# Layer 1 of a four-layer kernel: expert chunks issued two to a state, B and C rows through TensorE, and the sums moved to GpSimd and VectorE

**Profile.** How to read it: one execution, slowest core, us unless ns; L and a number is a source line. 1 busy time by engine, 2 the same in 40 slices (tenths; PEclk the granted TensorE clock), 3 DMA queues, 4 the chain that set the end, 5 groups by cost and what they waited for, 6 DMA issues and landing times.

```text
span 2127.3 us, 24038 instructions
## 1 busy us (share of the span) xinstructions
PE 1622.4 (76%) x8656; PEld 793.8 (37%) x8656; DVE 1178.6 (55%) x2372; ACT 1016.8 (48%) x1658; POOL 215.1 (10%) x152
## 2 busy tenths in 40 slices
PE   5877878877779889888886767777687577686886
PEld 2444445444445445444443222322222322221442
DVE  4676696659665564755763423223222777674532
ACT  4666665666404223132235767666575023332576
POOL 1241151322100000000000000000000000000003
PEclk8988999988879999999997767667566568876899
DMA  4322232225121001010033301203010022021002
GB/s 168 89 61 60 50 89 62 54 48 179 36 79 46 16 17 45 1 47 15 2 105 115 94 29 45 64 16 100 15 52 23 26 76 58 29 57 54 1 2 65
DMA packets 91621, 116.30 MB, mean 55 GB/s; under 512 B 10096, under 2 KB 71536, under 8 KB 91120
## 3 DMA queue, kind: packets, MB, share of 16 engines
q1 hardware_dynamic: 89808, 110.05, 18.1%
q0 software_dynamic: 1696, 4.72, 0.7%
HBM read 83.27 MB, written 31.46 MB: 54 GB/s over the span
## 4 chain that ended last, share of the span: by engine, by line
PE 39%; DVE 18%; ACT 10%; issue 3%; DMA 1%; SPq 1%; POOL 0%; DVEq 0%; POOLq 0%; ACTq 0%
PE ps L1158 8%; PE ps L865 5%; DVE neg_max L1913 4%; PE ps L876 4%; PE ps L864 4%; ACT scratch L1507 3%; ACT ps L1489 2%; PE ps L1071 2%; PE ps L1022 2%; DVE gated L1684 2%; DVE hidden L1688 2%; ACT tanh L1388 1%; DVE mixture_sum L1710 1%; PE ps L1126 1%; ACT weights_even L1507 1%
## 5 line engine op out<-in xcount | busy, mean ns | idle before, releaser
L1507 ACT ACTIVATE scratch<-ps 128x1024 f32<-128x1024 f32 x272 | 274.3, 1020 | 235.4 <-PE ps L1132 61.6
L1913 DVE TENSOR_REDUCE neg_max<-ps 128x2 f32<-128x1024 f32 (+2 forms) x224 | 232.1, 1067 | 101.4 <-PE ps L1071 100.1
L887 PE MATMUL ps<-xnt,weights_even 128*128 128x512 f32 x256 | 153.0, 729 | 109.3 <-ACT hidden L1371 61.4
L1158 PE MATMUL ps<-scratch,values 128*32 128x512 f32 (+3 forms) x1280 | 186.1, 667 | 11.2 <-ACT scratch L1507 5.6
L1388 ACT ACTIVATE tanh<-ps 128x512 f32<-128x512 f32 x88 | 52.5, 597 | 285.4 <-PE ps L865 285.4
L1489 ACT ACTIVATE ps<-ps 128x512 f32<-128x512 f32 x256 | 150.8, 589 | 59.8 <-PE ps L1117 59.8
L1774 DVE TENSOR_TENSOR_SCAN scratch<-scratch 128x512 f32<-128x512 f32 x128 | 157.4, 1268 | 0.2 <-ACT scratch L1460 0.2
L1684 DVE SCALAR_TENSOR_TENSOR gated<-tanh,ps 128x512 f32<-128x512 f32 x88 | 60.3, 686 | 156.4 <-ACT tanh L1388 156.4
L1926 DVE COPY head_out<-ps 128x512 f32<-128x512 f32 x48 | 33.0, 688 | 190.8 <-PE ps L1158 190.5
L887 PEld LDWEIGHTS ps<-xnt,weights_even 128*128 128x128 f32 x256 | 53.6, 223 | 190.4 <-ACT hidden L1371 80.9
L864 PE MATMUL ps<-xnt,weights_odd 128*128 128x512 f32 x176 | 107.0, 692 | 12.9 <-DVE hidden L1688 8.7
(11 more groups left out here) (316 smaller groups left out, 2917.7 us busy)
## 6 DMA issues: line engine op xcount, KB each, us to landing
scratch<-state_rows SPq DMA_DIRECT2D x64, 512.0 KB, 4.8
scratch<-parts_scratch SPq DMA_DIRECT2D x288, 96.0 KB, 2.3
parts_scratch<-weights_even SPq DMA_DIRECT2D x168, 128.0 KB, 2.4
weights_odd<-in_l SPq DMA_DIRECT2D x8, 519.5 KB, 6.5
weights_even<-in_l SPq DMA_DIRECT2D x1, 4096.0 KB, 16.0
weights_odd<-in_l SPq DMA_DIRECT2D x1, 4096.0 KB, 15.0
parts_scratch<-gated SPq DMA_DIRECT2D x15, 128.0 KB, 2.4
slots_scratch<-head_out SPq DMA_DIRECT2D x5, 256.0 KB, 5.2
```

The lines of the kernel that those rows point to most:

```text
L887: pe.matmul(ps[:, up_bank(0, n), :], W(0, "w1")[:, P * f:P * (f + 1)], tokens(n // NF[0]), start=True, stop=True).then_inc(q[0, "up_ready" ...
L1158: mm = pe.matmul(ps[32 * i:32 * i + 32, PV, q0:q0 + n], lhs, buf[:, slot, col:col + n], start=first_, stop=True, skip_group_check=True)
L1507: act.activation(dst, src, ACT.Exp).then_inc(q[l, "exp_done"], 1)
L1913: ins = dve.tensor_reduce(dst, ps[:, base:base + 2, col:col + n], AX.X, ALU.max, negate=True)
```

**Starting point.**

| | before |
|---|---|
| time, median of three | 2130.77 us (2128.14 to 2136.76) |
| profiled execution | 2129.06 us, its span 2127.3 us |
| TensorE busy | 1622.4 us (76%), 8656 products |
| VectorE busy | 1178.6 us (55%) |
| ScalarE busy | 1016.8 us (48%) |
| GpSimd busy | 215.1 us (10%) |
| first layer | scans from 46.8 us to 578 us of the span |
| scan of 128x512, VectorE | 157.4 us for 128, mean 1268 ns |
| expert sum of 128x128 in the second layer, VectorE | mean 344 ns |

**Task.**

```python
def _selective_scan(x, dt, A, Bm, Cm, D):
    def step(h, inp):
        x_t, dt_t, B_t, C_t = inp
        dA = jnp.exp(dt_t[:, :, None] * A[None, :, :])
        dB = dt_t[:, :, None] * B_t[:, None, :]
        h = dA * h + dB * x_t[:, :, None]
        y = jnp.einsum('bds,bs->bd', h, C_t) + D * x_t
        return (h, y)
...
xc = conv of x_part over 4 tokens + conv_b; x_conv = silu(xc)
dt = softplus(x_conv @ dt_w.T + dt_b); Bm = x_conv @ B_w.T + B_b; Cm = x_conv @ C_w.T + C_b
y = _selective_scan(x_conv, dt, A, Bm, Cm, D) * silu(z); s = y @ out_w.T + out_b
...
h = gelu(einsum('btd,edf->ebtf', xn, w1) + b1); y = einsum('ebtf,efd->ebtd', h, w2) + b2
g = silu(einsum('ebtd,bte->btd', y, comb))
...
x = x + s * g          # then three layers of attention and experts
```

**Modification.**

- Schedule: two expert chunks go with every state, where four went with every second one; their banks are UP and PV. The head and tail tables are laid out anew, and the second layer's first projection stands behind the last state.
- B and C rows: they are split into three bf16 parts, stacked on 96 partitions (two steps of ScalarE and VectorE each, b1 to b3), and TensorE makes each row on all partitions in PSUM by a product with a 0/1 selector. The two rows of a state have two pairs of banks. The copies through DRAM are gone.
- State sum: GpSimd adds both halves in SBUF, where the skip term D x was put by ScalarE; TensorE's additions are gone. hc has two buffers instead of three.
- Expert sums: VectorE scales and adds each finished expert from PSUM into an SBUF sum, behind the next state; ScalarE's scaling and TensorE's additions are gone.
- The second layer's weights come in two transfers instead of nine.

```diff
+    sel = np.zeros((P, 2 * NST, P), f)
+    for n in range(2 * NST):
+        sel[[n, 2 * NST + n, 4 * NST + n], n] = 1
...
-HEAD0_AT = {0: (("hx", 0),), 1: (("hx", 1),), 2: (("hx", 2),), 3: (("hx", 3),), 4: (("cv", 0), ("hz", 0)), 5: (("cv", 1),),
-            6: (("xv", 0),), 7: (("gate", 0), ("zs", 0)), 8: (("ge", 0), ("dt", 0)), 9: (("dt", 1), ("cw", 0)),
-            10: (("br", 0), ("mb0", 0)), 12: (("hl", 0),), 13: (("ds", 0),)}
-TAIL0_AT = {0: ("yg",), 1: ("op",), 2: ("cb",), 4: ("nm",), 5: ("tr",)}
-HEAD0_FIRST = [("hx", c) for c in range(4)] + [("cv", 0), ("cv", 1), ("gate", 0), ("hz", 0), ("xv", 0), ("zs", 0),
-               ("dt", 0), ("dt", 1), ("br", 0), ("ge", 0), ("hl", 0), ("cw", 0), ("ds", 0)]
+HEAD0_AT = {0: (("hx", 0),), 2: (("hx", 1),), 3: (("hx", 2),), 4: (("hx", 3),), 5: (("hz", 0),), 6: (("cv", 0), ("zs", 0)),
+            7: (("cv", 1),), 8: (("xv", 0), ("gate", 0)), 9: (("dt", 0),), 10: (("dt", 1), ("ge", 0)), 11: (("br", 0), ("cw", 0)),
+            12: (("mb0", 0), ("hl", 0), ("b1", 0)), 13: (("mb1", 0), ("b2", 0), ("ds", 0), ("y0", 0)), 14: (("b3", 0),)}
+TAIL0_AT = {0: ("yg",), 1: ("op",), 3: ("cb",), 4: ("nm",), 5: ("tr",)}
+HEAD0_FIRST = [("hx", c) for c in range(4)] + [("cv", 0), ("cv", 1), ("hz", 0), ("gate", 0), ("xv", 0),
+               ("dt", 0), ("dt", 1), ("br", 0), ("b1", 0), ("b2", 0), ("hl", 0), ("b3", 0), ("zs", 0), ("ds", 0), ("ge", 0), ("y0", 0)]
 HEAD0_USES = 9
 
 
@@ -415,34 +420,20 @@
             n = NST * b + s
             out.append(("s", 0, b, n))
             if n == 0:
-                out += [("mb0", 0, 0, 0), ("mb1", 0, 0, 0)]
+                out += [("cw", 0, 0, 0), ("mb0", 0, 0, 0), ("mb1", 0, 0, 0)]
+            if s % 2 == 0 and n:
+                out.append(("sc", 0, (n // 2 - 1) // E0, n // 2 - 1))
+            out.append(("f" if n + 1 < STATES else "fl", 0, (n + 1) // NST, n + 1))
             if s % 2 == 0 and n + 2 < STATES:
                 out.append(("da", 0, (n + 2) // NST, n + 2))
             if b:
                 out += [(what, 0, b - 1, 0) for what in TAIL0_AT.get(s, ())]
-                if s == 3:
-                    out.append(("mb1", 0, b, 0))
-            if s % 2 == 1 and s < 15:
-                out.append(("sc", 0, n // 2 // E0, n // 2))
-            elif s % 2 == 1:
-                out.append(("sc", 0, b, n // 2))
+            if b and s == 1:
+                out.append(("tg", 0, b - 1, 0))
             if b + 1 < NB:
                 out += [(what, 0, b + 1, k) for what, k in HEAD0_AT.get(s, ())]
-            m = n // 2 + 1
-            if s % 2 == 0 and m < EXPERTS:
-                out.append(("f", 0, m // E0, m))
-            elif s % 2 == 0 and m == EXPERTS:
-                out.append(("fl", 0, b, 0))
-            if b and s == 0:
-                out.append(("ac", 0, b - 1, n // 2 - 1))
-                out.append(("tg", 0, b - 1, 0))
-            elif s % 2 == 0 and s > 3:
-                out.append(("ac", 0, b, n // 2 - 1))
-                if s == 4:
-                    out.insert(len(out) - 1, ("ac", 0, b, n // 2 - 2))
-            if b == NB - 1 and s == 14:
-                out.append(follow[0])
-    out += [("ac", 0, b, EXPERTS - 1)] + follow[1:2] + [("tg", 0, b, 0), ("yg", 0, b, 0), ("op", 0, b, 0)] + follow[2:3] + [("cb", 0, b, 0)] + follow[3:4]
+    out += [follow[0], ("sc", 0, b, EXPERTS - 1), follow[1], ("tg", 0, b, 0), ("yg", 0, b, 0), ("op", 0, b, 0)]
+    out += follow[2:3] + [("cb", 0, b, 0)] + follow[3:4]
     out += [("nm", 0, b, 0), ("tr", 0, b, 0)]
...
-            return (2, UP)[f % 2] if l == 0 else UP
-
-        def mixture_of(l, b):
-            return ps[:, PV, :].rearrange("p (j d) -> p j d", j=TB) if l == 0 else faccs[b % 2][:, :, :]
+            return (UP, PV)[f % 2] if l == 0 else UP
 
         def head_bank(b, k):
-            return (0, 1, 2, 3, 0, 1, 3, 0, 1)[k] if b == 0 else 3
+            return (0, 1, 2, 3, 0, 1, 2, 3, 0)[k] if b == 0 else MI
...
-            def expert_up(m):
-                for n in range(4 * m, 4 * m + 4):
+            def expert_up(k):
+                for n in range(PER_STATE * k, PER_STATE * (k + 1)):
                     if n >= 2:
                         pe.wait_ge(q[0, "hidden_ready"], n)
                     f = n % NF[0]
                     pe.matmul(ps[:, up_bank(0, n), :], W(0, "w1")[:, P * f:P * (f + 1)], tokens(n // NF[0]),
                               start=True, stop=True).then_inc(q[0, "up_ready"], 1)
 
-            def expert_down(m):
-                if m:
-                    pe.wait_ge(q[0, "y_free"], m + 1)
-                for n in range(4 * m, 4 * m + 4):
+            def expert_down(k):
+                for n in range(PER_STATE * k, PER_STATE * (k + 1)):
+                    if n and n % 4 == 0:
+                        pe.wait_ge(q[0, "y_free"], n // 4 + 1)
                     pe.wait_ge(q[0, "hidden_ready"], n + 2)
                     f = n % NF[0]
                     for j in range(TB):
...
-            def skipped(b):
-                pe.wait_ge(q[0, "xconv_ready"], b + 1)
-                if b:
-                    pe.wait_ge(q[0, "yg_ready"], b)
-                pe.matmul(ps[:, 0, :], diag[:, 2 * KC, :], xconv[:, 0, :], start=True, stop=True,
-                          skip_group_check=True).then_inc(q[0, "y_begun"], 1)
-
-            def added(n):
-                pe.wait_ge(q[0, "hc_ready"], 2 * n + 1)
-                pe.matmul(ps[:, 0, :], eye, hc[n % 3][:, 0, :], start=False, stop=True, skip_group_check=True)\
-                  .then_inc(q[0, "state_added"], 1)
+            def state_rows(n):
+                pe.wait_ge(q[0, "bcs_ready"], n // NST + 1)
+                if n >= 2:
+                    pe.wait_ge(q[0, "hc_ready"], 2 * (n - 1))
+                for k in range(2):
+                    mm = pe.matmul(ps[:, 2 * (n % 2) + k, :], sel[0:6 * NST, n % NST + NST * k, :],
+                                   bcs[n // NST % 2][0:6 * NST, :], start=True, stop=True)
+                mm.then_inc(q[0, "bc_rows"], 1)
...
-            def expert_added(m):
-                pe.wait_ge(q[0, "y_free"], m + 2)
-                pe.matmul(ps[:, PV, :], eye, qk[:, m % 2, :], start=False, stop=True, skip_group_check=True)\
-                  .then_inc(q[0, "expert_added"], 1)
-
             def biases_mixed(l, b):
                 n = NE[l]
                 pe.wait_ge(q[l, "cwt_ready"], start[l, "cwt_ready"] + b + 1)
-                if l == 0 and b:
-                    pe.wait_ge(q[l, "combined"], b)
                 for j in range(TB):
-                    mm = pe.matmul(ps[:, MI if l else PV, P * j:P * (j + 1)], cwt[0:n, P * j:P * (j + 1)], W(l, "b2")[0:n, :],
+                    mm = pe.matmul(ps[:, MI, P * j:P * (j + 1)], cwt[0:n, P * j:P * (j + 1)], W(l, "b2")[0:n, :],
                                    start=(j == 0), stop=True, skip_group_check=True)
                 mm.then_inc(q[l, "bias_ready"], 1)
...
                     elif what == "s":
-                        if n:
-                            if n % NST == 1:
-                                if b == 0:
-                                    pe.wait_ge(*head_read[1])
-                                skipped(b)
-                            added(n - 1)
-                    elif what == "yg" and b == NB - 1:
-                        added(STATES - 1)
+                        if n == 0:
+                            pe.wait_ge(s_sel, 16)
+                            pe.wait_ge(q[0, "head_seen"], HEAD0_USES)
+                            state_rows(0)
+                        if n + 1 < STATES:
+                            state_rows(n + 1)
                     elif what == "mb0":
                         pe.wait_ge(*mi_read)
                         weights_turned(l, b)
-                        mi_read = (q[l, "cwt_ready"], start[l, "cwt_ready"] + b + 1)
                     elif what == "mb1":
                         biases_mixed(l, b)
-                    elif what == "ac":
-                        expert_added(n)
+                        mi_read = (q[l, "bias_seen"], start[l, "bias_seen"] + b + 1)
...
-            def expert_hidden(m):
-                for n in range(4 * m, 4 * m + 4):
+            def expert_hidden(k):
+                for n in range(PER_STATE * k, PER_STATE * (k + 1)):
...
-            def expert_scaled(m):
-                b, e = m // E0, m % E0
-                act.wait_ge(q[0, "y_ready"], 4 * m + 5)
-                act.wait_ge(q[0, "cw_ready"], b + 1)
-                if m >= 2:
-                    act.wait_ge(q[0, "expert_added"], m - 1)
-                for j in range(TB):
-                    ins = act.activation(qk[:, m % 2, P * j:P * (j + 1)], ps[:, YB, P * j:P * (j + 1)], ACT.Identity,
-                                         scale=cws[b % 2][:, j, e:e + 1])
-                ins.then_inc(q[0, "y_free"], 1)
...
+                rows_ = ps[0:2 * NST, head_bank(b, 8), :]
```

(141 more changed lines are left out.)

64 lines of the change are left out of this document (27 added, 37 removed).

**Predicted.** It took the order of hand-offs, no full engine, to bound the first layer. Three batches 12 us shorter (36), a few more in the last and about 5 in the first made 45, counted as 42: 2089 us, range 2052 to 2122.

**Effect.** Run time went down by 3.1%.

| | before | after |
|---|---|---|
| time, median of four | 2129.45 us (2127.99 to 2136.76) | 2063.84 us (2062.32 to 2069.28) |
| ratio, with its 95% interval | | 0.969 (0.9661 to 0.9719) |
| span of the profiled execution | 2127.3 us | 2061.2 us |
| VectorE busy | 1178.6 us | 1211.6 us |
| TensorE busy | 1622.4 us | 1565.1 us |

The account below looks back on a forecast made before the run.

Parts of the forecast that it names:

- The hand-offs bound it: First layer: four expert chunks meet two banks, TensorE idles 88.0 us for ScalarE; about 27 us a batch of waits should go.
- TensorE loses 14 us of work a batch: TensorE, each state: drops an fp32 addition (0.9 us) and half an expert addition (0.4), gains two row products; near 94 a batch.
- the forecast's estimate: TensorE's two bf16 row products of a state, one instruction each, were estimated at 0.2 us.
- VectorE becomes the fullest engine, 112 us busy and 11 of waits, 123 us a batch: First layer's batches: VectorE rises from 97.5 us busy to 112; with about 11 of waits, 123 a batch, 12 less.
- The terms behind the 112: VectorE, each state: four products from 0.63 to 0.68 us, expert sums add 0.69 us; 15 us a batch more.
- GpSimd's doubled additions disturb little, because the products read PSUM: GpSimd adds twice as often, mostly beside VectorE products reading PSUM, which stay at 0.68 us; a state's two scans suffer little.
- The forecast's way to end slower: PSUM products do not spare VectorE, TensorE held within one state of it: 145 us a batch, 2165 us; chance slower 0.08.
- its own 1.0 us a state: Slower case: cost to VectorE of the second GpSimd addition in each state, if PSUM products do not spare it.
- the 12 us of the others and a few more: Last batch: saves 12 us like two others, plus a few because the next layer's projections no longer precede its last state.
- instead of 5: First batch of the first layer: expected to save about 5 us.

**Why the prediction was right in direction and range, and a third too small.**

The time was forecast at 2089 us, 42 less, within 2052 to 2122; it was 2063.8, which is 65.6 less.

**Main cause.** VectorE, which does the scans, waits less: over the layer's states its idle time fell from 148.3 to 47.0 us, while its busy time rose from 380.4 to 410.1. Before, TensorE and ScalarE held each other up, and VectorE waited for what stood behind that in TensorE's list. ScalarE's list had two table loads of 1.28 us and four exponentials ahead of the GELUs that empty TensorE's two banks, and TensorE sent four chunks at a time. The change breaks this loop: TensorE's idle time for ScalarE ahead of the chunks' products fell from 88.0 to 5.2 us within 450 us. Two experiments on the kernel before show that breaking it is enough. Placing the chunks ahead of the exponentials and the head and tail pieces, with nothing else changed, took it from 2131.7 to 2040.6 us. Two chunks at every state, with nothing else changed but ScalarE's scaling put behind them, took it from 2131.8 to 2026.5. The change does both.

In the changed kernel these two parts carry some 40 of the 65.6 us, and the rest of the change the others. With both undone it took 2103.6 us: 10 us came back ahead of the first scan, where four chunks stand ahead of the first row products, 24 in the four batches, and the others behind them. With the grouping alone undone it took 2074.5.

**"The hand-offs bound it": right.** The forecast named TensorE's idling for ScalarE with four chunks and two banks, and said that most of it would go. It did, though TensorE now idles 47.0 us, within the same 450 us, for VectorE's expert sums, which the forecast did not have. That the place of the chunks in the list matters as much as their number was not seen.

**"TensorE loses 14 us of work a batch": about true, and worth nothing by itself.** TensorE's busy time in the second and third batch fell from 107.1 and 111.0 to 98.2 and 97.3 us, so by 9 and 14; the two row products of a state took 0.60 us in the timeline, where the forecast's estimate makes 0.4. With TensorE's two additions in the kernel before narrowed to 16 of 512 columns (what they add in the other columns is left out) and all else kept, the time was 2133.8 against 2131.8 us. The narrowed state additions took 14.5 us instead of 45.9 within 400 us, but the chunks' products took 13.7 us more, as the granted clock in the second batch went from 0.94 to 0.86, and the rest became waits.

**"VectorE becomes the fullest engine, 112 us busy and 11 of waits, 123 us a batch": right for the batches that carry a head and a tail, partly by luck.** The second and third took 123.2 and 120.9 us, with VectorE busy 107.7 and 108.9 and idle 15.5 and 12.0. The terms behind the 112 were each off, and the errors cancel. Its four products of a state were to cost 0.2 us more, and cost 0.4 less (187.3 us in the layer before, 161.8 after): the forecast took an undisturbed pair, 1.27 us, for the price before, while beside GpSimd's additions the 256 products needed 1.46 us a pair. The expert sums were to cost 0.69 us a state and cost 0.56 (35.7 us for the layer's 128). The head's and tail's own operations on VectorE, put at nothing, grew by 4 and 6 us in these two batches. That VectorE bounds the layer was shown by doing its expert sums on 16 of 128 columns: it was busy 16.9 us less over the states, and the kernel took 20.2 us less.

**"GpSimd's doubled additions disturb little, because the products read PSUM": right, and worth more than was said.** With the products reading a fixed pair of rows in SBUF instead, the changed kernel took 2110.3 us, 46.5 more; the product with row B then took 1055 ns instead of 676. The scans did pay: 16 of the 64 pairs took 3.12 to 3.14 instead of 2.33 us, but 9 pairs had been slowed before. The Trainium skill, page SBUF — State Buffer, section Who interferes with whom, says that a VectorE instruction with two SBUF inputs contends with a GpSimd instruction that reads SBUF, and one with at most one SBUF input, outside the two-port modes, does not. By that rule the trace agrees in both halves: 1.27 us for two products from PSUM beside two additions, 3.12 for two scans. The forecast's way to end slower, products that are not spared, was put at 145 us a batch and 2165 us; its own 1.0 us a state on 123 makes 139, and the other 6 have no price there. The kernel with products from SBUF had 130.2 and 129.9 us in its second and third batch.

**The term that was mis-sized: the last batch, and a little the first.** The forecast gave the last batch the 12 us of the others and a few more; it gave 33.8. It has no head, so VectorE is busy only 92.5 us in it, and the batch has to be measured against that. Before, VectorE idled 36.9 us in it, 34.8 of them in three waits for late items of TensorE (14.3 for the next layer's first projection, 12.1 for the third batch's output projection, 8.4 for its last state addition); after, 1.6 us. Several parts of the change are each enough for this: the last batch took 94.5 us in the kernel before with only the chunks placed ahead, 95.7 with two chunks at every state, and 91.1 in the changed kernel with both undone. The second and third batch gave 13.8 and 14.7 us, near the 12. The first batch gave 9.4 instead of 5. Against that stand 3.0 us at the start and 6.9 us between the last state and the update of x, which the forecast did not have. Moving the next layer's projection alone behind the last state shortened the last batch to 106.1 us in the one execution profiled, the fastest of ten, and left the gain open: 2125.4 against 2131.8 us, ratio 0.9973 (0.9942 to 1.0003).

**What was missed altogether: the price of the rest.** Two chunks at every state in the kernel before ran 37 us faster than the whole change. Over the states its VectorE was busy 380.1 us, that of the changed kernel 410.1; idle 39.7 and 47.0. Those 30 us account for most of the 37: 35.7 of expert sums, 4.4 of scans and some 15 of head and tail operations stand against 25.5 that the products from PSUM save, all against the kernel before. Whether the work taken from TensorE and ScalarE would have paid beside two chunks at every state was not tried; in that kernel TensorE was the fullest engine, busy for 101.7 of the 108.1 us of the second batch.

**Left open.** The changed kernel with both parts undone (four chunks, behind the other pieces) is still 28 us under the kernel before. Over the states it is 48 of 71.6 us shorter, 480.8 us against 528.7 before and 457.1 with the whole change, and VectorE idles 76.0 us in it, though TensorE idles 94.5 us for ScalarE again. The new head and tail tables, the sums, the rows in PSUM and the later projection are all in that, and were not tried apart. Moving only ScalarE's scaling of the expert sum behind the next four GELUs made the kernel before slower, 2152.8 us: TensorE's weight loads then waited 71.1 us for the scaling.

**What to carry to other kernels.**

When engines with lists in fixed order feed each other, look first at what stands ahead of the item that frees a buffer: moving one item in the list was worth 91 us here, where cutting the busiest engine's busy time over the states by 9% (TensorE, 422.2 to 382.5 us, by narrowing two additions) was worth nothing. Before work is moved off an engine, ask whether it will be the bound after the waits are gone, and which engine will be; here the work went to the one that was. Size each stage against its own busy time, since a stage without the usual side work has more idle time to give back.

**What the runs showed of the hardware.**

- VectorE products of 128x512 fp32 with one operand in PSUM took 676 ns on average beside GpSimd's additions; with both in SBUF the product with row B took 1011 to 1055 ns, and GpSimd's addition 1748 to 1761 instead of 1302 to 1320.
- TensorE's granted clock, as a mean over a batch, was 0.94 and 0.90 in the middle batches before (TensorE busy 107.1 of 137.1 and 111.0 of 135.6 us), 0.97 in both with two chunks at every state (101.7 of 108.1 and 100.5 of 107.9), 0.86 in both with narrowed additions (99.4 of 137.3 and 99.2 of 136.2), and 0.88 and 0.86 in the changed kernel (98.2 of 123.2 and 97.3 of 120.9).
- A switch between GELU and exponential costs ScalarE 1283 ns each way, at every second state. The Trainium skill, page ScalarE: Activation LUTs, section What ACT_TABLE_LOAD costs, gives about 1283 ns for the load, and the trace has the same; it adds a drain of about 1380 ns to each switch, and of that the timeline shows no trace: the load at 535.87 follows an operation that ends at 535.85, and the exponentials begin at 537.16, as the load ends.
